# First normalised input transposed by TensorE, down product in 17 passes, identity products in the end part

**Trace summary.** One profiled execution on the slowest core, in us unless ns is written; L12 is line 12 of the kernel. 1 busy time (PEld: TensorE's weight loads), 2 busy tenths in 40 slices (PEclk: granted clock), 3 DMA queues, 4 the chain that ended last, 5 costly groups with the idle time before them and its releaser, 6 DMA issues.

```text
span 2769.0 us, 115385 instructions
## 1 busy us (share of the span) xinstructions
PE 2540.6 (92%) x50178; PEld 1404.4 (51%) x50178; DVE 2031.5 (73%) x4226; ACT 1989.0 (72%) x3789; POOL 1204.2 (43%) x1692
## 2 busy tenths in 40 slices
PE   5876877999999999999999999999999999999797
PEld 3544644445644466445654466445654556444333
DVE  5878866867888489866888489875888579765533
ACT  3652455887778867887778867787778867786784
POOL 3664466216643268124752167223762267311210
PEclk9998999999999999999999999999999999999998
DMA  5214332325423253325433243324533253232310
GB/s 142 48 38 81 62 69 73 66 40 99 109 55 79 58 120 76 78 52 85 107 73 78 56 96 89 84 46 74 111 86 69 43 102 87 57 73 44 94 32 17
DMA packets 470497, 203.82 MB, mean 74 GB/s; under 512 B 282462, under 2 KB 459974, under 8 KB 469966
## 3 DMA queue, kind: packets, MB, share of 16 engines
q1 hardware_dynamic: 466366, 193.58, 33.3%
q10 hardware_dynamic: 3600, 2.50, 0.4%
HBM read 46.48 MB, written 32.51 MB: 29 GB/s over the span
## 4 chain that ended last, share of the span: by engine, by line
PE 53%; DVE 15%; ACT 10%; DMA 7%; POOL 5%; issue 5%; SPq 5%; ACTq 0%; DVEq 0%; POOLq 0%
PE pR L740 20%; PE pV L977 14%; PE pS L936 9%; ACT ub L1279 6%; DVE nmaxa L1574 6%; PE pS L740 5%; PE pV L842 3%; PE pR L750 2%; DMA xT<-ua 2%; SPq L691 2%; SPq L2555 2%; POOL ua L2098 1%; DMA scr<-ub 1%; DMA xT<-xhb 1%; DMA ua<-ua 1%
## 5 line engine op out<-in xcount | busy, mean ns | idle before, releaser
L1279 ACT ACTIVATE ub<-pS 128x512 f32<-128x512 f32 x2048 | 1048.5, 609 | 178.8 <-PE pS L936 175.8
L1574 DVE TENSOR_REDUCE nmaxa<-pS 128x1 f32<-128x1024 f32 x512 | 620.9, 1217 | 146.0 <-PE pS L740 143.3
L1221 ACT ACTIVATE ua<-pS,nmaxa 128x1024 f32<-128x1024 f32 x384 | 427.9, 1115 | 249.4 <-DVE nmaxa L1574 246.0
L740 PE MATMUL pS<-ua 128*32 128x512 f16 x8192 | 543.3, 385 | 54.7 <-ACT ua L1221 28.2
L977 PE MATMUL pV<-ub,vaug 128*17 128x512 f32 x4096 | 537.2, 598 | 0.0
L2098 POOL TENSOR_TENSOR ua<-ua,rz 128x256 f32<-128x256 f32 x512 | 331.5, 660 | 272.2 <-DVE rz L1583 268.9
L936 PE MATMUL pS<-ub 50*128 50x512 f16 x1920 | 337.8, 386 | 8.6 <-ACT ub L1279 1.6
L740 PE MATMUL pR<-wgu,xT 128*32 128x352 f16 x6144 | 288.1, 322 | 35.8 <-DMA xT<-ua 18.4
L740 PEld LDWEIGHTS pS<-ua 128*32 128x32 f16 x8192 | 209.8, 97 | 215.7 <-ACT ua L1221 50.5
L936 PEld LDWEIGHTS pS<-ub 50*128 50x128 f16 x1920 | 93.6, 93 | 359.9 <-ACT ub L1279 311.3
L842 PE MATMUL pV<-ua 128*32 128x128 f32 x6144 | 241.9, 279 | 28.7 <-POOL ua L2098 25.6
(11 more groups left out here) (272 smaller groups left out, 3947.7 us busy)
## 6 DMA issues: line engine op xcount, KB each, us to landing
ua<-ua SPq DMA_DIRECT2D x378, 128.0 KB, 2.8
ub<-scr SPq DMA_DIRECT2D x264, 64.0 KB, 2.5
scr<-ub SPq DMA_DIRECT2D x30, 512.0 KB, 4.3
x<-in_L_attn_x SPq DMA_DIRECT2D x32, 256.0 KB, 4.0
between<-x SPq DMA_DIRECT2D x28, 256.0 KB, 3.2
ub<-between SPq DMA_DIRECT2D x28, 256.0 KB, 3.5
out<-ub SPq DMA_DIRECT2D x28, 256.0 KB, 3.6
ub<-scr SPq DMA_DIRECT2D x192, 32.0 KB, 1.9
```

The lines of the kernel that those rows point to most:

```text
L740: i = e.matmul(dst[j:j + 32], w[:, j:j + 32], m, start=start, stop=stop)
L1221: e.activation(EA[n % 4], pS[:, 1024 * (n % 2):1024 * (n % 2) + 1024], ACT.Exp, bias=nmaxa[:, n % 32:n % 32 + 1], accum_out=zz[:, n % 8:n ...
L1279: e.activation(EB[(4 * n + hl) % 8], pS[:, 512 * hl:512 * hl + 512], ACT.Exp).then_inc(e1_in, 1)
L1574: e.tensor_reduce(nmaxa[:, n % 32:n % 32 + 1], pS[:, 1024 * (n % 2):1024 * (n % 2) + 1024], AXX, ALU.max, negate=True).then_inc(max0_in, 1)
```

**Old kernel.**

| what | value |
|---|---|
| measured time, median of 3 runs | 2751.39 us (2750.29 to 2752.31) |
| the profiled execution | 2770.79 us, span 2769.0 us |
| mean granted TensorE clock | 0.977 |
| busy share of PE, DVE, ACT, POOL | 92%, 73%, 72%, 43% |
| chain that ended last, by engine | PE 53%, DVE 15%, ACT 10%, DMA 7%, POOL 5%, issue 5%, SP queue 5% |
| first 20 us | PE idle |
| 2740 to 2750, 2750 to 2760, 2760 to 2769 us | granted clock 0.78, 0.67, 0.66 |

**Task.**

```python
x = L0_attn_x
x = x + _L0_attn_ref(_layernorm(x, axis=-1), Mq, Mk, Mv)       # 8 heads of 64
x = x + _L0_ffn_ref(_layernorm(x, axis=-1), w_gate, w_up, w_down)   # 256 -> 704 -> 256, FP4 quantise + dequantise
x = x + _L1_attn_ref(_layernorm(x, axis=-1), w_qkv, ...)       # 16 heads of 16, q and k normalised per head
x = x + _L1_ffn_ref(_layernorm(x, axis=-1), W, b, R, A, B)     # W plus top-2 of 8 experts of rank 16

def _L0_attn_ref(x, Mq, Mk, Mv):
    q = (x @ Mq).reshape(B, H, C, K)
    k = (x @ Mk).reshape(B, H, C, K)
    v = (x @ Mv).reshape(B, H, C, V)
    scores = jnp.einsum('bhqk,bhck->bhqc', q, k).reshape(B * H, C, C)
    att = jax.nn.softmax(scores / jnp.sqrt(jnp.float32(K)), axis=1)
    ...

def _L0_ffn_ref(x, w_gate, w_up, w_down):
    gate = fp4_linear(x, w_gate)
    y = fp4_linear(x, w_up)
    h = jax.nn.silu(gate) * y
    return fp4_linear(h, w_down)
```

**Change tried.**

- The first normalised input is transposed by TensorE in four pairs of tiles (`start_T`), and its high and low halves are made from PSUM. Inputs and weights are loaded in turns, each weight has a semaphore of its own, and query projections wait for the query weight alone. The loads that ScalarE's queue issued move to SP's queue, and `prep` loads earlier.
- The hidden row of the down product is 1408 values wide, not 1536. Its sixth block of 128 holds the last 64 high values and the last 64 low ones, so that this block takes two products, not three (`wd` has its high half twice in that block).
- In the end part TensorE multiplies the identity by itself (`keep_running`) ahead of some transposes and one product.
- `PLACES` has new numbers for the start part and for batches 0 and 1. These lists are left out below.

```diff
 
 
 
...
@@ -749,24 +770,43 @@
                 n = src.shape[0]
                 return e.matmul(dst, src, ident[0:n, 0:n], is_transpose=True)
 
+            def keep_running(n):
+                for _ in range(n):
+                    e.matmul(pS[:, 0:128], ident[:, :], ident[:, :])
             def project(b, pair, w, jp):
                 for h in range(2):
                     for k in range(2):
                         yield
                         if h == k == 0:
                             u = take(("qk0", b, pair, w, jp))
-                            e.wait_ge(tr_in["0"][pair // 2], 16 * (b + 1))
+                            if b:
+                                e.wait_ge(tr_in["0"][pair // 2], 16 * b)
+                            else:
+                                e.wait_ge(m_in, w + 1)
+                                freed(("xT", pair))
                         i = mm3(bank(u)[:, 256 * h:256 * h + 256],
                                 parts((mq, mk)[w], k, slice(128 * (jp + h), 128 * (jp + h) + 128)),
                                 columns_of_pair(xT0, k, pair), start=(k == 0), stop=(k == 1))
                 i.then_inc(r_full[u.bank], 1)
 
             @timed("PE")
+            def start_T(b):
+                for tp in range(4):
+                    yield
+                    if tp == 0:
+                        e.wait_ge(const_in, 3)
+                        keep_running(12)
+                    u = take(("xT", tp))
+                    e.wait_ge(xh_in["0"], 2 * tp + 2)
+                    for t in range(2):
+                        for k in range(2):
+                            i = transpose(by_pairs(bank(u))[:, t, k, :], xh0[:, 2 * tp + t, 128 * k:128 * k + 128])
+                    i.then_inc(r_full[u.bank], 1)
+            @timed("PE")
             def ln0(b):
-                if b == 0:
-                    yield
-                    e.wait_ge(const_in, 14)
-                    e.wait_ge(m_in, 3)
                 for n, (w, jp) in enumerate(((0, 0), (0, 2), (1, 0), (1, 2))):
                     yield from project(b, 0, w, jp)
 
...
@@ -778,7 +818,11 @@
                             yield
                             if t == k == 0:
                                 u = take(("v0", b, tp), two=False)
-                                e.wait_ge(tr_in["0"][tp // 2], 16 * (b + 1))
+                                if b:
+                                    e.wait_ge(tr_in["0"][tp // 2], 16 * b)
+                                else:
+                                    e.wait_ge(m_in, 3)
+                                    freed(("xT", tp))
                             i = mm3(bank(u)[:, 256 * t:256 * t + 256], columns_of(xT0, k, 2 * tp + t),
                                     parts(mv, k, slice(0, 256)), start=(k == 0), stop=(k == 1))
                     i.then_inc(r_full[u.bank], 1)
...
@@ -869,8 +913,12 @@
                             if k == 0:
                                 u = take(("dn", b, t - 1), two=False)
                                 e.wait_ge(trh_in[(t - 1) % 2], 16 * (4 * b + (t - 1) // 2 + 1))
-                            i = mm3(bank(u)[:, 0:256], [hT[b > 0][(t - 1) % 2][:, 6 * l + k, :] for l in range(2)],
-                                    parts(wd, k, slice(0, 256)), start=(k == 0), stop=(k == 5))
+                            hidden, w = hT[b > 0][(t - 1) % 2], parts(wd, k, slice(0, 256))
+                            if k < 5:
+                                mm3(bank(u)[:, 0:256], [hidden[:, k, :], hidden[:, 6 + k, :]], w, start=(k == 0), stop=False)
+                            else:
+                                by_columns(bank(u)[:, 0:256], hidden[:, k, :], w[0], False, False)
+                                i = by_columns(bank(u)[:, 0:256], hidden[:, k, :], w[1], False, True)
                         i.then_inc(r_full[u.bank], 1)
 
             def general(b, hg):
...
                     u = take(("mT", tp))
+                    if hf == 1 and tp == 2:
+                        e.wait_ge(e1_in, 256 * NB)
+                        keep_running(18)
                     e.wait_ge(xh_in["M"], 8 * b + 2 * tp + 2)
                     for t in range(2):
...
                     u = take(("ghT", b, hf))
+                    if half_ == 1:
+                        e.wait_ge(e1_in, 256 * NB)
+                        keep_running(14)
                     e.wait_ge(gh_in, b + 1 + (half_ or 0))
                     for t in range(4):
...
                     u = ring["base", b, t]
+                    if half_ == 1 and t == 4:
+                        e.wait_ge(e1_in, 256 * NB)
+                        keep_running(4)
                     freed(("ghT", b, t // 4))
                     i = mm3(bank(u)[:, 0:256], [ght[:, l, 128 * t:128 * t + 128] for l in range(2)],
...
                         u = take(("qkT", b, tp, w_), two=False)
+                        if w_ == 0 and tp in (0, 2):
+                            e.wait_ge(e1_in, 256 * (NB - 1))
+                            keep_running((10, 34)[tp // 2])
                         e.wait_ge(hmd_in, tp + 1)
                         e.wait_ge(hmp_in, tp + 1)
...
                         i = transpose(bank(u)[0:w, 0:rn], tqw[4 * (n % 2) + 1][0:rn, c0:c0 + w])
+                        if w < 128:
+                            i = e.matmul(bank(u)[w:2 * w, 0:rn], tqw[4 * (n % 2) + 1][0:rn, c0:c0 + w], ident[0:rn, 0:rn])
                         i.then_inc(r_full[u.bank], 1)
                 yield
...
@@ -1166,29 +1228,20 @@
                 high(("qk0", b, pair, w, jp), sh[:, w, 0, jp:jp + 2, :], 1 / WS, lambda v: v.rearrange("p (h n) -> p h n", h=2))
 
             @timed("ACT")
+            def start_weights(b):
+                for n, (name, dst, scale) in enumerate((("mq", mq, WS / 8), ("mk", mk, WS), ("mv", mv, WS))):
+                    yield
+                    e.wait_ge(raw0_in[n], 16)
+                    e.activation(dst[:, 0, :, :], raw[name], ACT.Copy, scale=scale).then_inc(w_hi, 1)
+            @timed("ACT")
+            def start_high(b):
+                for tp in range(4):
+                    yield
+                    high(("xT", tp), xT0[:, 2 * tp:2 * tp + 2, 0, :, :], 1.0, by_pairs)
+            @timed("ACT")
             def ln0(b):
-                if b == 0:
-                    yield
-                    e.wait_ge(raw0_in, 48)
-                    for n, (dst, scale) in enumerate(((mv, WS), (mq, WS / 8), (mk, WS))):
-                        e.activation(dst[:, 0, :, :], raw[("mv", "mq", "mk")[n]], ACT.Copy, scale=scale).then_inc(w_hi, 1)
-                    for hf in range(2):
-                        at = slice(4 * hf, 4 * hf + 4)
-                        e.wait_ge(xh_in["0"], 4 * hf + 4)
-                        e.copy(hl0[:, at, 0, :], xh0[:, at, :]).then_inc(hi_in["0"], 1)
-                    e.dma_start(raw["qkv"], r2(a["L1_attn_w_qkv"])).then_inc(raw1_in, 16)
-                    e.dma_start(raw["proj"], r2(a["L1_attn_w_proj"])).then_inc(raw1_in, 16)
-                    e.dma_start(bqkv[:, :], rows(a["L1_attn_b_qkv"][0:512])).then_inc(raw1_in, 16)
-                    e.dma_start(bproj[:, :], rows(a["L1_attn_b_proj"])).then_inc(raw1_in, 16)
-                    for k in range(2):
-                        e.dma_start(bval[:, k:k + 1], a["L1_attn_b_qkv"][512 + 128 * k:640 + 128 * k].rearrange(
-                            "(p a) -> p a", a=1)).then_inc(raw1_in, 16)
-                    e.dma_start(bmoe[:, :], rows(a["L1_ffn_b"])).then_inc(raw1_in, 16)
-                    for c, name in enumerate(("g_q", "be_q", "g_k", "be_k")):
-                        e.dma_start(gb[:, c:c + 1], a["L1_attn_" + name].rearrange("(a n) -> a n", a=1).to_broadcast([8, 16])).then_inc(raw1_in, 16)
-                    e.dma_start(small[:, 0:256], a["L1_ffn_A"].rearrange("n r d -> (n r) d")).then_inc(raw1_in, 16)
-                    e.dma_start(small[0:8, 256:512], a["L1_ffn_R"]).then_inc(raw1_in, 16)
                 for n, (w, jp) in enumerate(((0, 0), (0, 2), (1, 0), (1, 2))):
                     yield
                     project(b, 0, w, jp)
...
@@ -1250,7 +1303,7 @@
 
                             e.wait_ge(trh_in[t % 2], 16 * (t // 2))
                         if t < 2:
-                            e.wait_ge(hz_in, t + 1)
+                            e.wait_ge(pv0_in, 64 * b + 64)
                         e.wait_ge(qh_in, 11 * t + 10)
                         e.copy(hlh[0][t % 2][:, 0, 0:FI], h_[0][t % 2][:, 0:FI]).then_inc(qh_in, 1)
 
...
                     for c0 in range(0, cols, 128):
-                        w = min(128, cols - c0)
-                        high(("w", n, c0), job_to(n, c0 // 128, w)[:, 0, :], WS, lambda v: v[0:w, 0:rn])
+                        high(("w", n, c0), job_to(n, c0 // 128, 128)[:, 0, :], WS, lambda v: v[:, 0:rn])
                 yield
                 for o in range(2):
                     for k in range(2):
...
 
-            def low_weights():
```

(173 more changed lines are left out.)

61 lines of the change are left out of this document (26 added, 35 removed), and 158 rows, old and new, of the table PLACES.

**Forecast.** TensorE was taken to bound the middle and waiting the start. From 2751.4 us it took 14 (start), 6 (down product), 3.5 (tail) and 1 (step into the last batch): about 2727 us, range 2715 to 2741 us.

**Outcome.** About level: a run takes 0.38% less time than it did.

| | before | after |
|---|---|---|
| median of 20 runs | 2752.82 us (2748.91 to 2763.41) | 2744.51 us (2735.94 to 2750.66) |
| the profiled execution, its span | 2770.79 us, 2769.0 us | 2740.36 us, 2738.6 us |
| mean granted TensorE clock of it | 0.977 | 0.987 |

The ratio after to before is 0.9962, with a 95% interval of 0.9952 to 0.9973: the kernel became 8.3 us faster by the medians, 10.5 us by the ratio. The forecast was 24 us faster.

A forecast was written before the change was run, and what follows sets the result against it.

The forecast's parts named there:

- The first attention step 15 to 18 us earlier: Start: projections about 10 us earlier and the 5.2 us stall gone, so first attention step 15 to 18 us earlier.
- I carry 14 us of it to the end: Start's gain: the first batch is shared by VectorE and GpSimd, so 14 us is carried to the end.
- The down product, 8.6 us of busy time, counted as 6 us: Down product: one pass of four matmuls less in each of 64 tiles; 8.6 us busy time, 6 us counted.
- The end part, 3.5 us in the tail and 1 us more at the step into the last batch: Tail: identity products fill pauses, 3.5 us back; step into the last batch 1 us more, less what they delay.
- The strongest way to the other side: First batches: quantisation and VectorE keep the gain; retimed order and two GpSimd operations add 10 us: 2757 us; no separate chance.

The follow-up runs named there:

- the 17 passes alone: Kernel before with only the down product cut from 18 to 17 passes: 2749.29 us, ratio 0.9973, 6.8 us less.
- The start alone: Changed kernel without the 17 passes and identity products, keeping the new order of batches 0 and 1: 2746.51 us (0.9965), again 2751.94 us (0.9973).

**Why the prediction was wrong.**

**The main cause: a block of work that the old start hid in its pause was moved onto the first attention.** Of its 24.5 us the forecast gave 14 us to the new start. VectorE centres and splits the weights of the second layer's attention in about 7.6 us. Before, it did that from 38.2 to 48.2 us, waits included, ahead of the first row maximum. The change loads these weights late and does the block from 68.8 to 76.4 us, among the row maxima, while the new pause of VectorE from 25 to 33 us stays nearly empty (1.2 us busy in 25 to 34 us). With the block put back into the pause the kernel took 2737.1 and 2737.7 us on two chips, ratios of 0.9929 both times, against 0.9962 and 0.9958 for the changed kernel in its two timings: its place costs about 8.5 us there (0.0031 of 2750 us). With the block moved in the same way in the old kernel, and nothing else, that kernel became 7.7 us slower (ratio 1.0025, 1.0010 to 1.0040).

The start times of one and the same row maximum, in us, show this in all eleven traces:

| start, place of the block | traces | 1st | 17th | 64th | 128th |
|---|---|---|---|---|---|
| old, in the pause | 4 | 45.7 to 48.1 | 83.8 to 87.5 | 205.4 to 211.3 | 466.0 to 469.9 |
| new, in the attention (the change) | 4 | 33.1 to 34.6 | 81.1 to 84.4 | 204.6 to 208.5 | 462.5 to 467.9 |
| new, in the new pause | 2 | 34.0 to 34.2 | 73.8 to 75.7 | 197.7 to 199.5 | 458.7 to 461.2 |
| old, in the attention | 1 | 44.7 | 90.9 | 214.5 | 476.8 |

On average the change leads the old start by 13.3 us at the first row maximum and by 2 to 3 us from the 17th on; with the block in the new pause the lead is 11.2 us at the 17th and 8.2 us at the 128th. Kernels of one kind differ by up to 6 us from trace to trace.

The mechanism is order in the engines' queues. Scores issued at 69.4 us get their row maximum only at 77.5 us, as VectorE has the block ahead of it. ScalarE has its part of the block ahead of an exponential whose row maximum was there at 68.8 us; it runs at 74.1 us, and TensorE stands for 4.4 us until it. The Trainium skill, page "PSUM — Partial Sum Buffer", section "Engine vs sequencer instructions", says that the queues of VectorE, ScalarE and GpSimdE are strictly first in, first out. The trace agrees: neither that row maximum nor that exponential is pulled ahead of the block.

**Step by step.**

- "The first attention step 15 to 18 us earlier": right. It came 15.0 us earlier, 33.1 us against 48.1.
- "I carry 14 us of it to the end": this is the step that failed. The forecast reasoned about how VectorE and GpSimdE share the first batch, but gave no price to the work that the old pause held, though the change moves that work and its loads. With the old start and both other parts the kernel took 2749.5 us, and the changed kernel on the same chip 2749.9 us: the start carried nothing there that can be timed. In that pair of traces the lead of the row maxima was 13.1 us at the first, 1.5 us at the 17th and 0 at the 128th. The block isn't the whole of the miss: with it in the new pause the start, with the new order of batches 0 and 1, is worth about 9 us (0.9929 against 0.9961 with the old start and both other parts), not 14. Where the other 5 us go isn't shown; in the row maxima the lead is already down from 13.0 us at the first to 11.2 us at the 17th.
- The down product, 8.6 us of busy time, counted as 6 us: right. Alone it brought 6.8 us (ratio 0.9973, 0.9959 to 0.9986). With the end part beside it and the old start it was 11.8 us, where the forecast had 10.5 us for these terms.
- The end part, 3.5 us in the tail and 1 us more at the step into the last batch: the 3.5 us are right in mechanism and size. The mean granted clock is 1.00 from 2720 to 2730 us after the change, instead of 0.67 from 2750 to 2760 us before it, and from the start of the last exponential to the end it is 33.3 us in six traces, where five without the identity products have 36.6 to 37.8. Alone this part was timed 3.6 us faster (0.9975 to 1.0003). The 1 us at the last batch isn't seen: from the last row maximum of the first attention to the last exponential it is 350.6 us with the 17 passes alone, and 349.6 to 350.3 us in the five traces that have the identity products as well. The Trainium skill, page "Advanced Engine Details and Errata", section "Clock Domains", says that the array's clock is gated to 1.2 GHz when it is idle; the trace agrees, with pauses of 4.3 and 4.1 us ahead of the slow products of the old tail (24 products in 1.47 us, not 0.84).
- The strongest way to the other side named a first batch bound by VectorE that keeps the start's gain from being carried. That is near to what happened, but its time of 2757 us added 10 us for the order and for GpSimdE's second operation, which no run showed.

**What stays open.** The start alone was timed 9.5 and 5.8 us faster than before, on two chips, but brought nothing beside the other two parts on a third. The three parts alone add up to 16 to 20 us, the whole change to 8.3 and 11.4 us. The intervals of single ratios are 3 to 5 us to either side, so part of this may be chance. Where the start alone has its time from isn't shown either. Batches 2 to 6 took 1574.1 and 1574.8 us in its two traces, and 1582.8 to 1587.1 us in three traces of kernels with the old start and 18 passes, though VectorE, ScalarE and GpSimd do the same instructions in the same order there. But the two executions traced were 2.7 and 5.4 us below the medians of their kernel, and TensorE was granted half clock for 3.4 and 6.8 us in these batches, against 10.2 to 17.1 us in the other three. With 17 passes it was 1578.3 and 1581.4 us with the old start, and 1575.2 to 1583.6 us in four traces with the new one. The new order of batches 0 and 1 was always changed together with the start, so its share is open too. A smaller loss is also only read: a wait of 2.4 us for a weight load at 62.7 us in VectorE's queue, ahead of the block.

**What to carry to other kernels.**

A pause that an engine has before its first real work may already hold other work. Before counting the pause as gain, list what runs in it, and find where the change puts that work: 15 us of lead at the start were worth nothing that could be timed beside the other parts with 7.6 us of weight preparation among the first row maxima, and some 8.5 us with it in the new pause. Read a gain as a lead at several places of the same sequence (first, 17th, 64th, 128th row maximum), not at its first step only, and in more than one pair of traces. Products that keep TensorE busy in the pauses of a dependent tail paid 3.3 to 4.5 us.

**What the runs showed of the hardware.**

The time of one and the same kernel follows the mean granted clock of its run. Over 27 runs of the kernel before on one chip, from 2747.8 to 2765.8 us, at clocks of 0.978 to 0.984, the correlation is -0.83, and 0.001 of clock goes with 2.7 us. On two other chips, with 18 and 23 runs, it is -0.81 with 1.7 us and -0.74 with 2.2 us. The profiled execution of before had 0.977 and 2770.8 us. A part of such a difference can be read from the waits of PE in batches 2 to 6, first in the kernel before (641 to 2228 us) and then in the second trace of the start alone (635 to 2210 us); the columns are total, times and longest, in us.

```profile
PE pR L740 <- DMA xT<-ua: 12.1, 7, 2.8
```

```profile
PE pR L761 <- DMA xT<-ua: 8.3, 8, 1.8
```

Single batches from 2 to 6 take 313.4 to 319.9 us in the eleven traces. In the kernel before, waits of 1.9 to 2.8 us for a DMA transpose at 795, 1113, 1746 and 2063 us each go with 3.4 us at the lower of the two clocks (1.2 GHz). The trace of before has four of its five middle batches at 317.0 us or more, that of after has one. One pair of traces would thus have put a gain of 30 us where 20 runs of each show 8.
